# Half-query units and paired keys in the attention stage, reordered local blocks

## The chip, the cores and the metric

The kernel runs on the eight cores of one Trainium2 chip. Each core gets the same weights and its own 512 tokens of 128 channels; the cores exchange nothing. A core has five engines with queues of their own, which wait for each other by semaphores: TensorE (PE, with its weight loads, PEld), VectorE (DVE), ScalarE (ACT), GpSimd (POOL) and the queue that issues DMAs (SP). The metric is the device time of one execution on the slowest core, in microseconds.

## The reference

Four parts follow each other on one activation `x`, each normalised by `_layernorm` (those lines of the reference, and the glue between the parts, are left out here). Attention with 16 heads of 8 channels over 512 tokens:

```python
q = (hidden_states @ Wq.T + bq).reshape(b, s, HEADS, HEAD_DIM)   # k and v likewise
q = q * SCALE
scores = jnp.einsum('bqhd,bkhd->bhqk', q, k)
probs = jax.nn.softmax(scores.astype(jnp.float32), axis=-1).astype(scores.dtype)
out = jnp.einsum('bhqk,bkhd->bqhd', probs, v).reshape(b, s, d)
return out @ Wo.T + bo
```

Then two layers of local attention (8 heads of 64 channels, windows of 64 tokens that see themselves and the window before), each with a gated feed-forward part:

```python
q = l2norm(q) * qs
k = l2norm(k) * ksc
q, k = rotary_xpos(q, k)
o = local_attention(q, k, v)
x = x + o.transpose(0, 2, 1, 3).reshape(b, n, INNER) @ wo
...
h = a * jax.nn.gelu(g, approximate=False)
x = x + h @ w2 + b2
```

Last a delta-rule mixer over chunks of 32 tokens and a gated feed-forward part with integer weights.

## The kernel before

The program is written out by hand: each engine has a list of instructions in a fixed order, and semaphores count what is done. The order is that of the Python loops in `attention_block`, `local_block` (called for both layers) and `delta_block`; nothing is scheduled by a planner. Between the blocks all engines meet.

*Attention.* Heads go in four groups of four (`NGROUP`, `GH`). `q` and `k` are split into a high and a low part (`qh`, `ql`, `kh`, `kl`), so that a matmul in the fast float format keeps their precision, and `group` (two matmuls over 32 rows, L252 and L254) spreads a group's four heads over the 128 rows of the array. ScalarE copies the result to `qg`, and to `kz`, where each head's rows lie among zeros; POOL clears `kz` at the start. `score` (L279) makes the scores of 128 queries against 512 keys of a head; DVE reduces them to the negative maximum (`maxima`, L488). When a group's 16 scores are through, POOL splits the maxima in three bf16 parts (L473 to L479), TensorE turns them into rows beside q (`turn_max`, L290) and ScalarE copies the whole as `qx` (L417). `exponent` (L303) computes the scores again, transposed (128 keys against 512 queries) with the maximum already subtracted, ScalarE takes exp (L413), and `weigh` (L314) multiplies four heads' probabilities with the values, four matmuls of 32 columns side by side. `turn_out` (L323) and `finish` (L496, L497) bring the result back and divide.

One loop over `SLOTS` steps orders all of this. Step n has score n, the exponent of step n - `LAG` (`LAG = GSTEPS + 6`, that is 22), every fourth step a weigh. There are 64 scores and 64 exponents. So 22 steps have scores alone, 42 have both, and 22 have exponents alone. PSUM has eight banks: three for scores, three for exponents (six from the last score on), one for the output and one for turned data.

*Norms.* `TokenNorm.of` takes statistics of four tiles of 128 tokens (L145, L148), adds epsilon (L150) and computes the reciprocal root by `rsqrt_steps`: eight dependent DVE instructions (L104 to L111). It is used eight times: at the start of attention and at its end, at the start of local block 0, at the end of local block 1, and four times in the delta block (x, y, d, z).

*Local block.* For each of four tiles of 128 tokens: projection (`project`, L642), rotation by three DVE products (L969, L975) and a POOL addition (L934), squares on ScalarE, their sums (L980), `roots` (L616, then the eight steps; on DVE for tiles 0 and 1, on POOL for tiles 2 and 3, `POOL_ROOTS = 2`), a POOL multiplication of k (L941), turning of q and k (`turn_qk`, L662), copies to `qz` (two of 64 rows, L852, each head's rows among zeros) and `kT`, scores (`score`, L689, 16 matmuls over 128 rows into 64 columns), maxima (L988), exp (L867), turning of the probabilities (L698) and their copy (L875), `weigh` (L713), scaling (L1005), turning, a ScalarE copy (L880), the output projection (L729) and the residual. The order of these per engine is written out at the end of each engine's function.

`keep_warm` (L179) issues matmuls whose result nobody reads, at fixed places and in fixed numbers.

## Time and profile before

| | |
|---|---|
| runs | 356.95, 354.97 and 356.05 us, median 356.05 |
| profiled execution | span 354.7 us on the slowest core (core 1), 350.6 us on the fastest |
| what lies around the span | 1.35 us, the median less the span (no separate time of this execution is shown) |
| busy, share of the span | PE 293.3 us, 83%; PEld 59%; DVE 227.6 us, 64%; ACT 155.2 us, 44%; POOL 26% |
| mean granted TensorE clock by core | 0.856 to 0.884 of 2.4 GHz |
| stages (start to start) | attention 0 to 109.0, local block 0 to 184.3, local block 1 to 253.9, delta to 354.7 |

The page lists for each engine how long it was busy, in forty slices of the span how busy each was and which clock TensorE was granted, then the costliest groups of instructions by line. The chain of waits that ended last covers the delta stage alone here. A matmul in plain fp32 has two records, one in the fast format (fp32r) or in bf16 has one; records of successive matmuls overlap, so a stream is priced by the distance between starts.

### The profile page before, as it was taken

How to read it: one execution, taken by the hardware profiler on the slowest of the kernel's cores; microseconds unless marked ns; L12 is line 12 of the kernel's file. 1: busy time of each engine (PE TensorE's matmuls, PEld its weight loads, DVE VectorE, ACT ScalarE, POOL GpSimd, SP SyncE). 2: the span in 40 equal slices, each digit the busy share in tenths (PEclk: the TensorE clock that was granted, in tenths of full speed). 3: DMA queues.
4: the chain of work that ended last, by engine and by line, in shares of the span. 5: the costliest groups of instructions: out<-in, count | busy, mean ns of one | idle time of the engine just before them, and what ended most of it. 6: DMA issues, size and time to landing. Idle time of an engine off the chain costs nothing. (4 is left out here: it accounts for less than half of the span.)

```text
span 354.7 us, 7008 instructions; the slowest of 8 cores (350.6 to 354.7 us)
## 1 busy us (share of the span) xinstructions
PE 293.3 (83%) x2700; PEld 210.3 (59%) x2700; DVE 227.6 (64%) x674; ACT 155.2 (44%) x289; POOL 93.1 (26%) x141
## 2 busy tenths in 40 slices
...
GB/s 97 254 278 21 2 0 1 2 0 0 2 0 72 172 204 0 2 3 2 0 0 56 50 2 0 2 2 0 3 2 2 2 1 2 4 4 2 3 0 30
DMA packets 10625, 11.31 MB, mean 32 GB/s; under 512 B 4704, under 2 KB 7648, under 8 KB 10592
## 3 DMA queue, kind: packets, MB, share of 16 engines
...
q14 instruction: 12, 0.10, 0.1%
...
## 5 line engine op out<-in xcount | busy, mean ns | idle before, releaser
L179 PE MATMUL ps<-ident 128*128 128x128 f32 x358 | 49.4, 302 | 10.1 <-DMA ident<-in_ident 3.8
L179 PEld LDWEIGHTS ps<-ident 128*128 128x128 f32 x358 | 47.4, 216 | 10.9 <-issue 7.0
L488 DVE TENSOR_REDUCE a_negm<-ps 128x1 f32<-128x512 f32 x64 | 40.7, 684 | 17.9 <-PE ps L279 17.8
L413 ACT ACTIVATE a_prob<-ps 128x512 f32<-128x512 f32 x64 | 34.2, 601 | 14.1 <-PE ps L303 13.8
L279 PE MATMUL ps<-a_kz,a_qg 128*128 128x512 f32 x64 | 31.2, 531 | 0.9 <-ACT a_kz L405 0.9
L303 PE MATMUL ps<-a_qx,a_kz 128*128 128x512 f32 x64 | 24.6, 420 | 0.0
L867 ACT ACTIVATE b_prob<-ps,b_low_scaled,b_root 128x128 f32<-128x128 f32 x64 | 23.2, 475 | 2.3 <-DVE b_low_scaled L989 2.3
L279 PEld LDWEIGHTS ps<-a_kz,a_qg 128*128 128x128 f32 x64 | 14.3, 239 | 16.0 <-DVE a_negm L488 9.3
L934 POOL TENSOR_TENSOR b_rot<-b_rot,b_swap 128x1024 f32<-128x1024 f32 x8 | 18.8, 2354 | 18.0 <-DVE b_swap L975 18.0
L473 POOL CAST a_m_pad<-a_negm 128x16 bf16<-128x16 f32 x4 | 1.0, 255 | 66.3 <-DVE a_negm L488 66.3
L314 PE MATMUL ps<-a_prob,a_va 128*32 128x512 f32 x128 | 17.0, 605 | 0.7 <-ACT a_prob L413 0.7
L689 PE MATMUL ps<-b_kT,b_qz 128*64 128x128 f32 x256 | 17.0, 289 | 0.0
L642 PE MATMUL ps<-b_wqkv,b_h_in 128*128 128x512 f32 x32 | 16.0, 635 | 0.5 <-ACT b_h_in L887 0.2
L689 PEld LDWEIGHTS ps<-b_kT,b_qz 128*64 128x64 f32 x256 | 15.0, 146 | 2.0 <-issue 2.0
L303 PEld LDWEIGHTS ps<-a_qx,a_kz 128*128 128x128 f32 x64 | 11.9, 195 | 6.8 <-ACT a_prob L413 5.2
L988 DVE TENSOR_REDUCE b_low<-ps 128x8 f32<-128x1024 f32 x8 | 9.7, 1219 | 6.6 <-PE ps L689 3.6
L405 ACT ACTIVATE a_kz<-ps,a_ones_rows 32x512 fp32r<-32x512 f32 x16 | 10.9, 679 | 5.6 <-PE ps L254 5.3
L1455 ACT ACTIVATE c_uw<-ps 128x256 f32<-128x256 f32 x4 | 1.5, 384 | 26.9 <-PE ps L1308 26.9
L969 DVE TENSOR_TENSOR b_rot<-ps,b_direct 128x1024 f32<-128x1024 f32 (+1 forms) x10 | 10.1, 1007 | 4.9 <-PE ps L642 4.5
L662 PE MATMUL ps<-ident,b_rot 128*128 128x128 f32 x64 | 9.5, 296 | 4.4 <-POOL b_rot L941 4.4
L1233 PE MATMUL ps<-c_w_taps,c_xp 128*128 128x256 f32 (+1 forms) x64 | 12.8, 367 | 0.1
L852 ACT ACTIVATE b_qz<-ps 64x512 f32<-64x512 f32 x16 | 9.5, 592 | 7.9 <-PE ps L662 7.6
...
## 6 DMA issues: line engine op xcount, KB each, us to landing
...
```

Of the source, the lines that this page charges most:

```text
L179: pe.matmul(m.ps[:, bank, 0:P], m.ident[:], m.ident[:], start=True, stop=True)
L279: pe.matmul(ps[:, SC + i % 3, :], qg[:, g, tile(qt)], kz[:, g, j, :], start=True, stop=True).then_inc(s.scored, 1)
L303: pe.matmul(ps[:, bank, :], kz[:, g, j, tile(kt)], qx[:, g, :], start=True, stop=True).then_inc(s.e_ready, 1)
L314: last = pe.matmul(ps[rows(j, QUAD), OUT, :], va[:, kt, GH * g + j, :], prob[:, q % 3, j, :], start=kt == 0, stop=kt == NT - 1)
L405: act.activation(kz[own, g, j, :], ps[own, STACK + 1, :], ACT.Identity, bias=m.ones_rows[own, 0:1]).then_inc(s.groups_done, 1)
L413: act.activation(prob[:, q % 3, j, :], ps[:, exponent_bank(e)[0], :], ACT.Exp).then_inc(s.exp_done, 1)
L488: dve.tensor_reduce(negm[:, g, qt, j:j + 1], ps[:, SC + i % 3, :], AX.X, ALU.max, negate=True).then_inc(s.maxed, 1)
L642: last = pe.matmul(ps[:, bank + i, :], h_in[:, tile(t)], w.wqkv[:, i * INNER:(i + 1) * INNER], start=True, stop=True)
L689: last = pe.matmul(ps[64 * half:64 * half + 64, SC(t) + a, tile(c)], qz[:, t % 2, a, c, 64 * half:64 * half + 64], kT[:, c, lo:lo + 2 * WI ...
L867: last = act.activation(prob[:, t % 2, a, c, :], scores(t)[:, at, :], ACT.Exp, bias=low_scaled[:, t % 2, at:at + 1], scale=root[:, t, head ...
L934: pool.tensor_tensor(rot[:, t, :, :], rot[:, t, :, :], swap[:, t % 2, :, :], ALU.add).then_inc(s.added, 1)
L1233: last = pe.matmul(to, xp[:, at:at + P], w.taps[:, k, columns], start=k == 0, stop=k == TAPS - 1)
```

## The change

In words, by part:

- *Attention units.* The loop works in eight units (`UNITS`) of half a group's queries. `LAG` falls from 22 to 14 steps: 14 with scores alone, 50 with both, 14 with exponents alone. A unit's exponent is two matmuls of 256 queries, for two key tiles, each with its own weights, into the halves of one bank; exp still takes 128x512. The weigh of a block has eight matmuls of 256 columns instead of four of 512. Maxima are split, turned and copied per unit, eight times half as wide.
- *Paired keys.* Two scores fill two banks and DVE reduces both in one instruction. Four banks hold two such pairs; three hold exponents, groups and maxima in turn; one the output.
- *Key copies.* Group 0: two by DVE, two by ScalarE. Group 1: four by ScalarE. Groups 2 and 3: one ScalarE copy of 128 rows to `kg` and four DMAs each into `kz`.
- *Start.* Weights for q and k come first and have a semaphore of their own; the scaling of q is put into the weights; `ql` and `kl` are each one DVE instruction from PSUM; POOL clears a quarter of `kz` before the first norm and the rest behind it. Eight warming matmuls instead of 13 ahead of the turning, three behind it, six behind the first groups, one each at steps 0, 2 and 14.
- *End.* The folding of the feed-forward biases is spread over steps 66 to 71 with `start_y`, which puts the output bias into the PSUM banks that the output projection adds to, so that the norm reads y from PSUM; the turned output is copied in halves by ScalarE and DVE. The preparation of the local tables on POOL is spread over the units.
- *Norms.* In all eight `TokenNorm`s the eight DVE steps become one POOL `tensor_tensor` with `ALU.pow` and exponent -0.5. The roots inside the local blocks and in the delta scan keep their steps.
- *Local block.* q is copied once (`qT`), and scores are 64-row matmuls on the rows of the head. The output copies move from ScalarE to DVE. The last tile's exp, turning, copy and weigh go in two halves. `POOL_ROOTS = 3`. The orders of DVE, TensorE and ScalarE are rearranged.

The diff, cut to its core:

```diff
+def rsqrt_power(pool, m, ready, done, v, y):
+    pool.wait_ge(ready, 1)
+    pool.tensor_tensor(y, v, m.minus_half[:].to_broadcast([P, v.shape[-1]]), ALU.pow).then_inc(done, 1)
...
-        rsqrt_steps(dve, c, self.var[:], self.root[:], self.tmp[:])
+        dve.tensor_scalar(self.var[:], self.mean_var[:, :, 1], LN_EPS, None, ALU.add).then_inc(self.var_done, 1)
+        dve.wait_ge(self.root_done, 1)
...
-    GSTEPS = NT * GH
-    STEPS = NGROUP * GSTEPS
-    LAG = GSTEPS + 6
-    GROUP_SLOT = (None, 4, 9, 14)
+    UNITS = 2 * NGROUP
+    USTEPS = NT // 2 * GH
+    STEPS = UNITS * USTEPS
+    LAG = USTEPS + 6
+    Q_SLOT, K_SLOT = (None, 2, 6, 10), (None, 4, 8, 12)
+    max_slot = lambda v: USTEPS * v + LAG - 2
+    turn_slot = lambda g: LAG + 2 * USTEPS * g + USTEPS + 14
...
+            def scores(p):
...
+                if k >= 2:
+                    pe.wait_ge(s.dve_served, k - 1)
+                for i in range(2):
+                    out = ps[:, SC + 2 * (k % 2) + i, :]
+                    pe.matmul(out, qg[:, g, tile(qt)], kz[:, g, j + i, :], start=True, stop=True).then_inc(s.scored, 1)
...
-                pe.matmul(ps[:, bank, :], kz[:, g, j, tile(kt)], qx[:, g, :], start=True,
-                          stop=True).then_inc(s.e_ready, 1)
+                pe.wait_ge(s.act_served, k - 2)
+                for i in range(2):
+                    last = pe.matmul(ps[:, EX + k % 3, half(i)], kz[:, g, j, tile(2 * pair + i)],
+                                     qx[:, v, :], start=True, stop=True)
+                last.then_inc(s.e_ready, 1)
...
+                if n < STEPS and n % 2 == 0:
+                    scores(n // 2)
+                if n in (0, 2, LAG):
+                    keep_warm(m, pe, OUT, 1, HALF)
+                if 0 <= n - LAG < STEPS:
+                    exponent(n - LAG)
+                q, u = divmod(n - LAG - WEIGH_LAG, GH)
+                if u == WEIGH_AT and 0 <= q < BLOCKS - 2:
+                    weigh(q)
+                if STEPS + 2 <= n < STEPS + 8:
+                    fold_bias(2 * (n - STEPS - 2))
...
-                dve.tensor_reduce(negm[:, g, qt, j:j + 1], ps[:, SC + i % 3, :], AX.X, ALU.max,
-                                  negate=True).then_inc(s.maxed, 1)
+                dve.tensor_reduce(negm[:, g, qt, j:j + 2], ps[:, bank:bank + 2, :], AX.X, ALU.max,
+                                  negate=True).then_inc(s.dve_served, 1)
...
-            pool.memset(kz[:].bitcast(F32), 0.0).then_inc(s.set_pool, 1)
+            pool.memset(kz[:, 0, :, :].bitcast(F32), 0.0).then_inc(s.zeroed, 1)
+            norm.invert(m, pool)
+            pool.wait_ge(s.xn_done, NT)
+            for g in range(1, NGROUP):
+                pool.memset(kz[:, g, :, :].bitcast(F32), 0.0).then_inc(s.zeroed, 1)
...
-    POOL_ROOTS = 2
+    POOL_ROOTS = 3
...
-                                             qz[:, t % 2, a, c, 64 * half:64 * half + 64], kT[:, c, lo:lo + 2 * WIN],
+                                             qT[own, t % 2, c, 64 * half:64 * half + 64], kT[own, c, lo:lo + 2 * WIN],
...
+                if t == NT - 1:
+                    pe.wait_ge(s.exp_half, 1)
+                    for c in range(4):
+                        last = pe.transpose(ps[:, SC(t), tile(c)], prob[:, t % 2, 0, c, :], m.ident[:])
+                    last.then_inc(s.turned_half, 1)
...
             turn_qk(0)
+            score(0)
             project(3)
-            score(0)
...
-            roots(dve, chain, rsqrt_steps, root_t[:, 0, :], 0)
             dve.wait_ge(s.squared, 2)
-            products(1)
+            rotate(1)
+            roots(dve, chain, rsqrt_steps, root_t[:, 0, :], 0)
+            rotate_swapped(1)
             sum_squares(1)
-            roots(dve, chain, rsqrt_steps, root_t[:, 1, :], 1)
             dve.wait_ge(s.squared, 3)
-            products(2)
+            rotate(2)
+            roots(dve, chain, rsqrt_steps, root_t[:, 1, :], 1)
+            maxima(0)
+            rotate_swapped(2)
             sum_squares(2)
-            maxima(0)
```

How the change moves instructions, at three places. TensorE in attention while scores run alone, before (L279 is a score, L252 and L254 a group's pair):

```order
L279 MATMUL ps<-a_kz,a_qg 128x512 x3
L252 MATMUL ps<-a_qh,a_sel_fast 128x512
L254 MATMUL ps<-a_ql,a_sel_fast 128x512
L279 MATMUL ps<-a_kz,a_qg 128x512 x2
L252 MATMUL ps<-a_kh,a_sel_fast 128x512
L254 MATMUL ps<-a_kl,a_sel_fast 128x512
L279 MATMUL ps<-a_kz,a_qg 128x512 x3
```

The same stretch after (L320 a score, L283 and L284 a group's pair, L330 the turning of a unit's maxima, L190 a warming matmul, L342 an exponent's matmuls):

```order
L320 MATMUL ps<-a_kz,a_qg 128x512 x2
L283 MATMUL ps<-a_qh,a_sel_fast 128x512
L284 MATMUL ps<-a_ql,a_sel_fast 128x512
L320 MATMUL ps<-a_kz,a_qg 128x512 x2
L283 MATMUL ps<-a_kh,a_sel_fast 128x512
L284 MATMUL ps<-a_kl,a_sel_fast 128x512
L283 MATMUL ps<-a_qh,a_sel_fast 128x256
L284 MATMUL ps<-a_ql,a_sel_fast 128x256
L330 MATMUL ps<-ident_bf,a_m_pad 128x128 x2
L320 MATMUL ps<-a_kz,a_qg 128x512 x2
L190 MATMUL ps<-ident 128x128
L342 MATMUL ps<-a_qx,a_kz 128x256 x4
```

Scores now stand in pairs with one half of a group between two pairs, and the first exponent follows 16 scores with all of the groups ahead of it.

DVE in a local block around the roots of tile 0, before (L969 and L975 are the rotation's products, L980 the sum of squares, L616 the lower bound of the sums):

```order
L980 TENSOR_REDUCE b_sums<-b_sq 128x16
L616 TENSOR_SCALAR b_sums<-b_sums 128x16
L104 TENSOR_SCALAR b_root<-b_sums 128x16
L105 TENSOR_TENSOR b_root_t<-b_root 128x16
L106 TENSOR_TENSOR b_root_t<-b_root_t,b_sums 128x16
L107 SCALAR_TENSOR_TENSOR b_root_t<-b_root_t 128x16
L108 SCALAR_TENSOR_TENSOR b_root<-b_root_t,b_root 128x16
L109 TENSOR_TENSOR b_root_t<-b_root 128x16
L110 SCALAR_TENSOR_TENSOR b_root_t<-b_root_t,b_sums 128x16
L111 SCALAR_TENSOR_TENSOR b_root<-b_root_t,b_root 128x16
L969 TENSOR_TENSOR b_rot<-ps,b_direct 128x1024
L975 TENSOR_TENSOR b_swap<-ps,b_swap 128x16x32 x2
```

and after (L1097 and L1108 the products, L1118 the sum, L740 the lower bound):

```order
L1118 TENSOR_REDUCE b_sums<-b_sq 128x16
L1097 TENSOR_TENSOR b_rot<-ps,b_direct 128x1024
L740 TENSOR_SCALAR b_sums<-b_sums 128x16
L104 TENSOR_SCALAR b_root<-b_sums 128x16
L105 TENSOR_TENSOR b_root_t<-b_root 128x16
L106 TENSOR_TENSOR b_root_t<-b_root_t,b_sums 128x16
L107 SCALAR_TENSOR_TENSOR b_root_t<-b_root_t 128x16
L108 SCALAR_TENSOR_TENSOR b_root<-b_root_t,b_root 128x16
L109 TENSOR_TENSOR b_root_t<-b_root 128x16
L110 SCALAR_TENSOR_TENSOR b_root_t<-b_root_t,b_sums 128x16
L111 SCALAR_TENSOR_TENSOR b_root<-b_root_t,b_root 128x16
L1108 TENSOR_TENSOR b_swap<-ps,b_swap 128x16x32 x2
```

One product of the next tile now stands between the sum and the roots, and the other two behind the roots.

POOL at the start, before (`a_kz` the keys among zeros, `a_m_pad` the parts of the maxima):

```order
L461 MEMSET a_va 128x2048
L463 MEMSET a_va 128x64
L464 MEMSET a_m_pad 128x2048
L465 MEMSET a_kz 128x8192
L473 CAST a_m_pad<-a_negm 128x16
```

and after:

```order
L556 MEMSET minus_half 128x1
L557 MEMSET a_va 128x2048
L559 MEMSET a_va 128x64
L560 MEMSET a_kz 128x2048
L135 ISA
L135 TENSOR_TENSOR a_norm_root<-a_norm_var,minus_half 128x4
L565 MEMSET a_kz 128x2048
L567 MEMSET a_m_pad 128x2048
L565 MEMSET a_kz 128x2048 x2
```

The large clearing of `a_kz` is cut in four, and three quarters of it stand behind the norm's power.

## Rows read from the trace of the kernel before

**Rows 1.** Busy time of each engine by stretch, clock and DMA at the end.
```profile
0.00:23.36 23.36, 13.43 (x48) 9.67 (x49) 12.73 (x28) 5.11 (x8) 10.77 (x8) 0.84 0.68 197
23.36:44.16 20.80, 20.77 (x40) 10.03 (x41) 13.01 (x21) 12.49 (x19) 1.00 (x4) 0.50 0.19 57
44.16:80.20 36.04, 34.62 (x177) 18.50 (x175) 27.30 (x47) 23.18 (x45) 2.03 (x8) 0.96 0.00 1
80.20:97.70 17.50, 15.59 (x91) 5.57 (x89) 1.68 (x4) 13.66 (x27) 11.01 (x14) 1.00 0.00 1
97.70:109.00 11.30, 8.59 (x52) 6.92 (x48) 6.41 (x42) 3.90 (x8) 0.00 (x0) 0.85 0.00 0
109.00:184.30 75.30, 63.24 (x532) 46.84 (x532) 52.46 (x124) 38.86 (x73) 36.61 (x57) 0.93 0.23 54
```
**Rows 2.** Timeline of the start: start us, length us, engine, line, operation.
```profile
3.78 5.72 PE L179 MATMUL ps<-ident 128*128 128x128 f32 x26 [3.78 <-DMA ident<-in_ident]
...
4.43 6.92 POOL L465 MEMSET a_kz<- 128x8192 f32 x1
...
5.38 6.00 DVE L150 TENSOR_SCALAR a_norm_var<-a_norm_mean_var 128x4 f32<-128x4 f32 x1
...
23.39 3.25 PE L279 MATMUL ps<-a_kz,a_qg 128*128 128x512 f32 x5 [0.86 <-ACT a_kz L405]
```
**Rows 3.** Timeline, TensorE, scores alone: one period.
```profile
31.59 0.79 PE L252 MATMUL ps<-a_qh,a_sel_fast 32*128 32x512 f32 x1
...
35.04 1.65 PE L279 MATMUL ps<-a_kz,a_qg 128*128 128x512 f32 x3
...
36.62 0.79 PE L252 MATMUL ps<-a_qh,a_sel_fast 32*128 32x512 f32 x1
```
**Rows 4.** Timeline, TensorE, both kinds; the last row groups 43 to 97.
```profile
49.66 0.50 PE L279 MATMUL ps<-a_kz,a_qg 128*128 128x512 f32 x1
...
52.73 0.50 PE L279 MATMUL ps<-a_kz,a_qg 128*128 128x512 f32 x1
...
54.10 0.50 PE L252 MATMUL ps<-a_qh,a_sel_fast 32*128 32x512 f32 x1
...
54.96 0.48 PE L303 MATMUL ps<-a_qx,a_kz 128*128 128x512 f32 x1
...
L303 PEld LDWEIGHTS ps<-a_qx,a_kz 128*128 128x128 f32 x64 | 11.9, 195 | 6.8 <-ACT a_prob L413 5.2
```
**Rows 5.** Timeline, ScalarE, exponents alone.
```profile
91.67 4.96 ACT L413 ACTIVATE a_prob<-ps 128x512 f32<-128x512 f32 x9 [0.57 <-PE ps L303]
```
**Rows 6.** The L616 lines of its own view (ns min/median/max); L934 and L988 grouped.
```profile
L616 DVE TENSOR_SCALAR b_sums<-b_sums x4: 1301/1304/1314, 122.5 to 198.0; 128x16 f32<-128x16 f32 x4
...
L934 POOL TENSOR_TENSOR b_rot<-b_rot,b_swap 128x1024 f32<-128x1024 f32 x8 | 18.8, 2354 | 18.0 <-DVE b_swap L975 18.0
...
L988 DVE TENSOR_REDUCE b_low<-ps 128x8 f32<-128x1024 f32 x8 | 9.7, 1219 | 6.6 <-PE ps L689 3.6
```
**Rows 7.** Timeline, local block 1, last tile and the end.
```profile
226.09 2.90 ACT L867 ACTIVATE b_prob<-ps,b_low_scaled,b_root 128x128 f32<-128x128 f32 x8
...
232.59 0.69 DVE L1005 TENSOR_TENSOR b_o<-ps,b_rden 128x512 f32<-128x512 f32 x1 [0.56 <-issue]
...
248.38 1.95 PE L179 MATMUL ps<-ident 128*128 128x128 f32 x16
```
**Rows 8.** Groups of 43 to 97: POOL's small subtraction.
```profile
L475 POOL TENSOR_TENSOR a_left<-a_negm,a_m_pad 128x16 f32<-128x16 f32 x3 | 0.7, 231 | 0.2
```
**Rows 9.** Timeline, DVE, the norm of local block 0.
```profile
110.56 0.33 DVE L150 TENSOR_SCALAR b_norm_var<-b_norm_mean_var 128x4 f32<-128x4 f32 x1
110.92 0.97 DVE L104 TENSOR_SCALAR b_norm_root<-b_norm_var 128x4 int32<-128x4 int32 x1
```
**Rows 10.** Timeline, TensorE, delta's warming matmuls.
```profile
329.18 8.90 PE L179 MATMUL ps<-ident 128*128 128x128 f32 x60
```
**Rows 11.** Timeline, ScalarE, copies of the folded weights.
```profile
105.18 1.60 ACT L454 ACTIVATE b_w_folded<-ps 128x341 f32<-128x341 f32 x3 [0.41 <-PE ps L392]
```

646 lines of the change are left out of this document (377 added, 269 removed).

## The prediction

> **What bounds the kernel now.** I read the stages first [rows 1], then each stage in order of time, since a chain that ended last covers only its last stage. The profiled execution spans 354.7 us on the slowest core; the three runs shown have a median of 356.05, so 1.35 us lie around the span, and I add them at the end. The attention stage takes 109.0 us [rows 1], the two local blocks 75.3 and 69.6, the delta stage 100.8. In attention four stretches have four different limits.
>
> Start: a 6.92 us POOL memset of `a_kz` begins at 4.43, and a DVE TENSOR_SCALAR on four columns takes 6.00 us, from 5.38 until that memset ends [rows 2]; the next one on four columns takes 0.17. The first score starts at 23.39.
>
> Scores alone (23.36 to 44.16): TensorE has work all the time at a granted clock of 0.50, 1.2 GHz [rows 1]. A period of 5.03 us (31.59 to 36.62) holds five scores and two group matmul pairs [rows 3]. Scores follow each other at 0.43, so a group pair with the change of shape before and after it costs (5.03 - 5 x 0.43)/2 = 1.44.
>
> Both kinds together: four scores, four exponent matmuls and one weigh take 3.07 us at 2.4 GHz (49.66 to 52.73) [rows 4]. 512-column matmuls follow at 0.235, the weigh takes 1.1 with its waits, a turning of the maxima 0.9 (54.10 to 54.96, and the wait for the change of shape ahead of it). For 16 steps: 32 x 0.235 + 4 x 1.1 + 0.93 + 0.8 for turning the output = 13.7, or 0.85 a step; 42 steps in 36.04, the first 1.7 us of it lost to the low clock. TensorE bounds it; DVE is busy 27.3 of 36 and ScalarE 23.2 [rows 1].
>
> Exponents alone (22 steps, to 97.7): ScalarE needs 0.545 each (4.96 for nine) [rows 5], and the turning of the last group's maxima stops it, so 17.5 us go by. Then 11.3 us of serial ends [rows 1].
>
> In a local block DVE sets the first half: the sixteen-column TENSOR_SCALAR ahead of the square roots takes 1.30 us in each of tiles 0 and 1 instead of 0.2, beside a POOL addition of 2.36 [rows 6]. Its second half is the chain of tile 3 [rows 7].
>
> **The change, part by part.**
>
> *Start.* POOL clears only a quarter of `a_kz` before the normalisation (6.92/4 = 1.7, done near 4.5), so the 6.00 us op falls back to 0.17. The eight steps of the square root (0.196 each, 1.57) become a POOL power. No row shows a power. Lower bound: POOL's 128x16 subtraction, 0.23, plus two handovers of 0.1 = 0.43. Upper bound: its 1024-column addition takes 2.36, so a column costs (2.36 - 0.23)/1008 = 2.1 ns [rows 6, 8]; a hundred times that for four columns is 0.85, with base and handovers 1.3. I take 0.65, nearer the subtraction: 0.9 gained where a norm is on the path, with 1.1 and 0.3 as the ends. TensorE: eight warming matmuls from 3.78 at 0.44 (13 in 5.72 [rows 2]) end at 7.3, four transposes 8.6, copy of xnT 9.3, three more warmings 9.9, then q. If the clock has risen by then (it does so near 9.3 in the present run, at the end of the same unbroken run of warming matmuls, and falls again in the hole behind them), q and k take 1.7 and not 3.7. Then kh 0.68, kl 0.69, the group pair 0.9, two DVE key copies 1.4 in parallel to ScalarE's two, and seven handovers: the first score near 16.4. **-7.0.**
>
> *Scores alone.* 14 steps instead of 22 precede the first exponent. DVE reads two banks in one reduction; its nearest row is the 128x1024 reduction of the local block, 1.22 us [rows 6], against 2 x 0.63. At 2.4 GHz a pair of scores (0.47) and a group pair (near 0.9) are TensorE's 1.4 at most, so the seven pairs go by DVE's 1.2 or slightly over: 8.5 us instead of 20.8. ScalarE's group copies (0.60 + 4 x 0.70 + 0.60 + 0.70 + 0.60 + 0.70 + 0.4 = 6.4) fit beside; the DMAs of keys for groups 2 and 3 are wanted only at step 32. **-12.3**, and nearly all of this depends on the clock (rival 1).
>
> *Together.* Now 50 steps. The exponent becomes two 256-column matmuls, each with its own weights. No row shows that shape: below it lies 2 x 0.107 = 0.215, half of a 512-column stream of 0.215 twice; above it the 0.195 of a weight load that is not hidden at all, 2 x 0.195 = 0.39 [rows 4]. Warming matmuls with a load for each record go at 0.122 (16 records in 1.95 us [rows 7]), the nearest row: 0.25. The weigh has 16 records instead of 8 and the same columns: 1.1 to 1.4, I take 1.2. The maxima are turned per unit, half as wide, 0.6 each. Sum over steps 14 to 63: 50 x 0.25 + 25 x 2 x 0.235 + 11 x 1.2 + 6 x 0.6 + 2 x 0.55 = 42.2. DVE needs 25 x 1.2 + 1 = 31, ScalarE 50 x 0.52 + 12 x 0.4 = 31: both have room.
> The Trainium skill (TensorE: Matmul & The Clock Gate, section LDWEIGHTS) says a load takes its columns at 1.2 GHz, 107 ns here. By it the exponent would stay at 0.215 and the stretch with its tail be 2.2 us shorter; no run of the present kernel shows the shape.
>
> *Tail.* 14 exponents, ScalarE's 0.545 each plus 1.2 of copies, 8.8. TensorE has more: 14 x 0.25 + 5 x 1.2 (weighs at steps 65, 69, 73, 75, 77) + 0.6 + 0.55 + the folded biases 2.7 (24 records, 97.68 to 101.2 now less what stands between, in future between exponents) + 1.7 for the new bias matmuls = 15.0, and 0.7 for the last. So 42.2 + 15.7 = 57.9 for what takes 53.5 now (44.16 to 97.7): **+4.4**. The halves cost here; their gain is the shorter lead and tail.
>
> *End.* The four y additions go (0.88), the norm loses 0.9, turning and copying in halves 0.6, half a weigh and copy 0.7. But ScalarE's four folded copies end at 106.78 [rows 11], 3.6 us after y's last matmul, and its normalisation queues behind them, so 0.9 of this stays unused. The waits to the next block remain. The four gains are 3.1 together, less that 0.9: **-2.2**, 11.3 becomes 9.1.
>
> *Local blocks.* Block 0: the norm's 0.33 and 0.97 [rows 9] lose 1.0 of port waiting (POOL now inverts first, then clears) and 0.9 of steps, and the shorter hole on TensorE (111.4 to 113.7) should keep the clock that reads 0.50 at 116 to 118: -0.9. **-2.8.** The middle, both blocks: by moving one product between the sum of squares and the roots, the POOL add is over before the TENSOR_SCALAR, 1.1 saved in tiles 0 and 1. exp(0) comes some 4 us earlier. Tile 2's roots move from POOL (3.5 us) to DVE (1.9, and 0.2 for the clamp), so its key is ready earlier and DVE's list longer. Tile 3's roots stay on POOL behind an addition that waits for a product that now stands later; following both lists by these durations I get its key turned only 0.5 to 1 earlier. Behind that, one q copy of 0.60 instead of two saves 0.6, the K=64 scores use four quarters and not two (1.97 to about 1.0; 1.97 if they don't run together), and the halves of the last tile hide half of exp (1.45) behind turn and copy, against 0.4 of extra fixed cost. From exp(3)'s end to scale_out is now 3.6 (228.99 to 232.59) [rows 7], then 2.3. Moving the output copies to DVE costs DVE 4 x 0.6, in its gaps of some 9 us. Together 2.0 a block, ends 0.5 and 3.5: **-4.0.**
>
> *Other norms.* Block 1's and delta's first and last are on the path: 3 x 0.9 = **-2.7**. Delta's y and d norms gain nothing: 60 records of warming matmuls run 329.18 to 338.08 [rows 10], and the first tile to turn is ready at 337.6; TensorE isn't free earlier.
>
> Sum: -7.0 - 12.3 + 4.4 - 2.2 - 2.8 - 4.0 - 2.7 = -26.6. 354.7 - 26.6 = 328.1 of span, **329.5 us** of time.
>
> **Rivals.**
> 1. *The clock stays at 1.2 GHz while scores run alone.* For: it did so for 23 us with TensorE busy throughout. In the new order TensorE will wait for DVE even more. Against: it starts that stretch dense and warm, and after 46 the clock holds through gaps (60 to 62 has 1.3 busy of 2). Price: 14 x 0.43 + 6 x 1.44 + 3 x 0.44 = 16.0 instead of 8.5, and 1.7 at the start of the mixed stretch: +9.2, 338.7. The slowest core decides, so one cold core is enough. Chance 0.28.
> 2. *The halves cost their loads in full.* 64 exponents x (0.39 - 0.25) = +9, 338.5. For: 0.195 a load, and no row shows a stream of 256 columns under a load. Against: the warming matmuls' 0.122. Chance 0.12.
> 3. *Slower: the power on POOL.* Six of the eight powers are on the path. From about 26.6/6 = 4.4 us more than I take, thus 5.1 each, the whole gain is gone; at 7 each it is 329.5 + 6 x 6.35 = 367.6. For: no row shows its price. Against: four columns only. Chance 0.05, of which 0.02 is near 5 each, where nothing can be told.
> 4. *The local blocks give nothing* (the POOL roots of tile 3 remain the bound, or holes cool the clock): +5, 334.5. Chance 0.10.
>
> **How the numbers follow.** My forecast 0.45, with its own range 324 to 334 (the ends of the power, the halves and the local blocks, not all at once). Range of all: 321 (loads wholly hidden -2.2, local blocks at 3.5 each -3, power at its lower end -1, and 2 of a faster tail) to 342 (rival 1 or 2 with a little of 4). 0.5% (1.8 us) is what a measurement of this kernel tells from no change. Faster 0.95: the forecast and rivals 1, 2 and 4; within 0.5% 0.02 and slower 0.03, both from rival 3.
>
> **What would show it.** First score at 16.4 and first exponent matmul at 25 from the start of the span; granted clock 1.00 (rival 1: 0.50) between them; exponent matmuls 0.125 apart in a pair (rival 2: 0.195); a step of both kinds at 0.85; attention ending near 92; POOL's power at 0.2 to 0.5; no 1.30 us TENSOR_SCALAR; the score group of a local tile near 1.0; delta's warming matmuls still ending where the turn begins. I would be wrong if the first exponent comes at 31 or later, or if DVE's pair reduction took well over 1.22.

## The result, and the profile after

The changed kernel takes 340.37 us (median of four runs, 339.84 to 341.55), the kernel before 355.83 (354.97 to 356.95) beside it: ratio 0.9565, 95% interval 0.9539 to 0.9591. It is faster, as forecast, and the time lies in the range of 321 to 342; but the gain is 15.5 us where 26.3 were forecast, and the time is 10.9 above the point of 329.5. It is also outside the 324 to 334 that the forecast gave itself; it lies in the whole range only because that range reached up for rival 1 or 2 with a little of 4.

The profiled execution spans 339.7 us on the slowest core, 4. The cores now lie further apart than before (332.4 to 339.7), so I read a second one, core 1:

```profile
core 1: 332.4 us, clock 0.914
core 4: 339.7 us, clock 0.882
```

Busy time by stretch on core 4, to set beside [rows 1] (length, busy time of PE, PEld, DVE, ACT, POOL with instruction counts, granted clock, DMA share, GB/s). The stretches are: start, scores alone, both kinds, exponents alone, end, local block 0, local block 1, delta:

```profile
0.00:15.59 15.59, 11.31 (x54) 8.80 (x55) 5.52 (x17) 6.55 (x12) 11.98 (x13) 1.00 0.62 175
15.59:27.72 12.13, 12.13 (x39) 6.34 (x39) 8.43 (x8) 6.43 (x11) 0.89 (x4) 0.76 0.84 265
27.72:73.89 46.17, 45.58 (x360) 31.17 (x359) 30.64 (x29) 29.08 (x60) 13.23 (x33) 0.95 0.03 9
73.89:90.52 16.63, 15.63 (x147) 10.76 (x146) 1.98 (x15) 9.21 (x19) 2.84 (x5) 1.00 0.01 2
90.52:100.44 9.92, 6.46 (x25) 4.42 (x25) 4.30 (x19) 3.29 (x8) 1.04 (x1) 0.82 0.00 0
100.44:173.78 73.34, 60.37 (x533) 44.77 (x533) 51.27 (x130) 33.52 (x67) 33.78 (x45) 0.91 0.19 55
173.78:241.25 67.47, 53.30 (x515) 38.50 (x515) 48.77 (x132) 34.10 (x68) 19.93 (x29) 0.98 0.07 15
241.25:339.70 98.45, 79.64 (x1254) 69.87 (x1254) 60.45 (x251) 18.56 (x38) 12.48 (x13) 0.74 0.02 5
```

The same view of attention on core 1:

```profile
15.63:25.55 9.92, 9.82 (x38) 5.09 (x38) 8.67 (x8) 6.34 (x11) 0.88 (x4) 1.00 0.89 285
25.55:69.90 44.35, 43.75 (x358) 29.57 (x358) 30.16 (x29) 28.86 (x60) 13.18 (x33) 1.00 0.07 16
69.90:86.58 16.68, 15.68 (x147) 10.74 (x146) 2.04 (x15) 9.28 (x19) 2.83 (x5) 1.00 0.01 2
86.58:96.52 9.94, 6.46 (x26) 4.35 (x25) 4.30 (x19) 3.30 (x8) 1.04 (x1) 0.83 0.00 0
```

Put beside the forecast, stage by stage (us; "before" is the core of [rows 1]):

| stage | before | forecast | after, core 4 | after, core 1 |
|---|---|---|---|---|
| start | 23.4 | 16.4 | 15.6 | 15.6 |
| scores alone | 20.8 | 8.5 | 12.1 | 9.9 |
| both kinds, and exponents alone | 53.5 | 57.9 | 62.8 | 61.0 |
| end | 11.3 | 9.1 | 9.9 | 9.9 |
| local block 0 | 75.3 | 70.5 | 73.3 | 71.0 |
| local block 1 | 69.6 | 66.7 | 67.5 | 67.6 |
| delta | 100.8 | 99.0 | 98.5 | 97.3 |
| span | 354.7 | 328.1 | 339.7 | 332.4 |

Of the 11.6 us by which core 4 misses the forecast, 8.5 are in attention and 2.8 in local block 0. Cores 1 and 4 run the same instructions, yet 7.3 us lie between them. Here TensorE's timeline in the scores alone, first of core 1, then of core 4 (start, length, engine, line, operation):

```profile
20.46 0.73 PE L320 MATMUL ps<-a_kz,a_qg 128*128 128x512 f32 x2
21.12 0.49 PE L283 MATMUL ps<-a_kh,a_sel_fast 32*128 32x512 f32 x1
21.78 0.73 PE L320 MATMUL ps<-a_kz,a_qg 128*128 128x512 f32 x2
22.45 0.49 PE L283 MATMUL ps<-a_qh,a_sel_fast 32*128 32x512 f32 x1
23.10 0.74 PE L320 MATMUL ps<-a_kz,a_qg 128*128 128x512 f32 x2
```

```profile
20.44 0.73 PE L320 MATMUL ps<-a_kz,a_qg 128*128 128x512 f32 x2
21.10 0.49 PE L283 MATMUL ps<-a_kh,a_sel_fast 32*128 32x512 f32 x1
21.76 1.15 PE L320 MATMUL ps<-a_kz,a_qg 128*128 128x512 f32 x2
22.84 0.79 PE L283 MATMUL ps<-a_qh,a_sel_fast 32*128 32x512 f32 x1
```

Up to 21.8 both cores go alike, a pair of scores and a group pair every 1.32 us. Then core 4's clock falls to 0.50, 1.2 GHz, in the middle of dense work, and stays there to about 32. In this execution four of the eight cores (3, 4, 5, 7) fell there, core 2 at a later place, and three (0, 1, 6) not at all in the first 80 us. Their spans are 336.1 to 339.7, 338.9, and 332.4 to 333.0.

What TensorE does while both kinds run, on core 1, to set beside [rows 4]:

```profile
33.00 1.07 PE L348 MATMUL ps<-a_prob,a_va 128*32 128x256 f32 x16
34.57 0.99 PE L342 MATMUL ps<-a_qx,a_kz 128*128 128x256 f32 x4
36.39 0.29 PE L330 MATMUL ps<-ident_bf,a_m_pad 128*128 128x128 bf16 x2
37.13 1.07 PE L348 MATMUL ps<-a_prob,a_va 128*32 128x256 f32 x16
40.22 1.07 PE L348 MATMUL ps<-a_prob,a_va 128*32 128x256 f32 x16
```

Four steps without a turn of the maxima take 3.09 us (37.13 to 40.22), four with one 4.13 (33.00 to 37.13).

POOL's power, and what it costs DVE in attention's first normalisation:

```profile
5.54 1.01 POOL L135 TENSOR_TENSOR a_norm_root<-a_norm_var,minus_half 128x4 f32<-128x4 f32 x1 [1.02 <-DVE a_norm_var L157]
```

```profile
5.22 0.17 DVE L157 TENSOR_SCALAR a_norm_var<-a_norm_mean_var 128x4 f32<-128x4 f32 x1
6.58 1.11 DVE L615 TENSOR_SCALAR a_xn<-x,a_norm_mean_var,a_norm_root 128x128 f32<-128x128 f32 x4 [1.20 <-POOL a_norm_root L135]
```

The small TENSOR_SCALAR is back at 0.17, but the power takes 1.01 us for four columns (1.01 to 1.04 in the eight places where it stands).

The last tile of local block 0 on core 1, which begins at 96.52: ScalarE, TensorE and DVE. It answers to [rows 7].

```profile
138.22 2.92 ACT L996 ACTIVATE b_prob<-ps,b_low_scaled,b_root 128x128 f32<-128x128 f32 x8 [1.83 <-DVE b_low_scaled L1127]
143.38 1.09 ACT L1008 ACTIVATE b_pT<-ps 128x512 f32<-128x512 f32 x2 [2.24 <-PE ps L822]
```

```profile
136.56 0.66 PE L857 MATMUL ps<-ident,b_o 128*128 128x128 f32 x4
138.84 1.16 PE L863 MATMUL ps<-b_wo,b_oT 128*128 128x128 f32 x8 [1.62 <-DVE b_oT L1113]
142.22 0.63 PE L857 MATMUL ps<-ident,b_o 128*128 128x128 f32 x4 [1.14 <-DVE y L1151]
142.68 0.60 PE L822 MATMUL ps<-ident,b_prob 128*128 128x128 f32 x4
143.12 0.60 PE L827 MATMUL ps<-ident,b_prob 128*128 128x128 f32 x4
```

```profile
136.76 1.23 DVE L1126 TENSOR_REDUCE b_low<-ps 128x8 f32<-128x1024 f32 x1 [1.16 <-issue]
138.10 0.69 DVE L1113 COPY b_oT<-ps 128x512 f32<-128x512 f32 x1
141.18 0.69 DVE L1145 TENSOR_TENSOR b_o<-ps,b_rden 128x512 f32<-128x512 f32 x1 [2.40 <-issue]
146.20 0.66 DVE L1145 TENSOR_TENSOR b_o<-ps,b_rden 128x512 f32<-128x512 f32 x1
```

The first half of the probabilities is ready near 139.7, half-way through ScalarE's eight exponentials, and the second at 141.14. Both halves are turned back to back at 142.68 and 143.12 (L822, L827), long after either was ready. The waits ahead of them run back as a chain: the output of tile 1 is turned at 136.56; its copy is now DVE's (L1113) and stands in DVE's list behind the maxima of tile 3, so it starts at 138.10; tile 1's projection (L863) waits for it, tile 2's weighing stands behind that projection though its own data is ready, tile 2's scaling (141.18) waits for the weighing, and tile 2's turned output (142.22) for the scaling and the residual. So from the end of the exponentials to the last scaling there are 5.06 us (141.14 to 146.20), where the kernel before had 3.6.

### The profile page after: what moved, and what is told of

Same layout as the page of the kernel before. It is cut to its first block and busy times, and to the rows that moved or that the text cites. A ratio compares the mean times of both kernels' runs of the same rounds, so it can differ in the third digit from the quotient of the medians.

```text
span 339.7 us, 7397 instructions; the slowest of 8 cores (332.4 to 339.7 us)
## 1 busy us (share of the span) xinstructions
PE 284.4 (84%) x2920; PEld 214.6 (63%) x2920; DVE 211.4 (62%) x598; ACT 140.8 (41%) x279; POOL 96.2 (28%) x141
## 3 DMA queue, kind: packets, MB, share of 16 engines
q1 hardware_dynamic: 10832, 11.13, 11.6%
## 5 line engine op out<-in xcount | busy, mean ns | idle before, releaser
L190 PE MATMUL ps<-ident 128*128 128x128 f32 x372 | 53.3, 306 | 8.8 <-DMA ident<-in_ident 3.6
L190 PEld LDWEIGHTS ps<-ident 128*128 128x128 f32 x372 | 50.9, 220 | 10.6 <-issue 6.6
L599 DVE TENSOR_REDUCE a_negm<-ps 128x2 f32<-128x1024 f32 x32 | 38.5, 1222 | 19.2 <-PE ps L320 18.8
L342 PE MATMUL ps<-a_qx,a_kz 128*128 128x256 f32 x128 | 25.9, 313 | 1.5 <-ACT a_prob L497 1.0
L342 PEld LDWEIGHTS ps<-a_qx,a_kz 128*128 128x128 f32 x128 | 20.8, 202 | 6.1 <-ACT a_prob L497 3.4
L320 PE MATMUL ps<-a_kz,a_qg 128*128 128x512 f32 x64 | 24.4, 466 | 0.3 <-DVE a_kz L628 0.2
L348 PE MATMUL ps<-a_prob,a_va 128*32 128x256 f32 x256 | 17.9, 385 | 0.0
L320 PEld LDWEIGHTS ps<-a_kz,a_qg 128*128 128x128 f32 x64 | 10.8, 210 | 7.2 <-issue 5.9
L863 PE MATMUL ps<-b_wo,b_oT 128*128 128x128 f32 x64 | 10.2, 307 | 4.0 <-DVE b_oT L1113 3.6
L1097 DVE TENSOR_TENSOR b_rot<-ps,b_direct 128x1024 f32<-128x1024 f32 (+1 forms) x10 | 10.1, 1007 | 3.7 <-PE ps L766 2.9
L863 PEld LDWEIGHTS ps<-b_wo,b_oT 128*128 128x128 f32 x64 | 8.6, 208 | 5.8 <-DVE b_oT L1113 5.5
L1383 PEld LDWEIGHTS ps<-c_w_taps,c_xp 128*128 128x128 f32 x64 | 11.1, 219 | 1.4 <-ACT c_xp L1612 0.4
L1745 DVE TENSOR_TENSOR c_w_eye_u<-c_w_eye_u,c_rank 128x60 f32<-128x60 f32 (+18 forms) x55 | 11.4, 242 | 0.2
```

The lines of the kernel that those rows point to most:

```text
L190: pe.matmul(m.ps[:, bank, at:at + P], m.ident[:], m.ident[:], start=True, stop=True)
L320: pe.matmul(out, qg[:, g, tile(qt)], kz[:, g, j + i, :], start=True, stop=True).then_inc(s.scored, 1)
L342: last = pe.matmul(ps[:, EX + k % 3, half(i)], kz[:, g, j, tile(2 * pair + i)], qx[:, v, :], start=True, stop=True)
L348: return pe.matmul(ps[rows(j, QUAD), OUT, 0:HALF], va[:, kt, GH * (v // 2) + j, :], prob[:, q % 3, j, half(i)], start=kt == 0, stop=kt == ...
L599: dve.tensor_reduce(negm[:, g, qt, j:j + 2], ps[:, bank:bank + 2, :], AX.X, ALU.max, negate=True).then_inc(s.dve_served, 1)
L863: last = pe.matmul(ps[:, OUT, 0:P], oT[:, c, tile(t)], w.wo[:, c, :], start=c == 0, stop=c == 3)
```

## The experiments

There are twelve runs, four at a time on one chip, each group with the kernel before beside it. On these three chips a part of the cores, in most executions, shows a granted clock of 0.81 through the local blocks (experiment 9), and an execution with such cores is some 6 to 8 us longer; so stages are compared between cores of like clock. "An execution without 0.81 in the local blocks" is read from its cores' mean clocks, all above 0.86. That says nothing of the delta stage: there some cores show 0.81 for 54 to 69 us, in the first profile of the kernel before (cores 2 and 3) as in experiments 1, 2, 4, 11 and 12, and need 100.4 to 102.5 us for it. The middle of delta in that first profile of the kernel before, on core 2 and then on core 0:

```profile
272.23:299.54 27.31, 26.59 (x344) 25.86 (x339) 22.70 (x117) 3.02 (x9) 4.42 (x4) 0.81 0.01 1
```

```profile
272.27:296.17 23.90, 20.90 (x250) 20.45 (x238) 22.58 (x115) 2.30 (x7) 4.41 (x4) 1.00 0.01 2
```

"All at 1.00" below means a core whose granted clock reads 1.00 over the whole stage.

**1, e1_after: the changed kernel again.** No edit.

> The changed kernel itself once more, as the base for the runs beside it. Theory A (part of the missing gain is the granted clock, which differs from core to core while scores run alone): again some cores keep 1.00 between the first score and the first exponent and need about 10 us for it, others fall to 0.50 and need about 12, and the cores that fell have the long spans; ratio near 0.957. Rival B (the cold stretch of the first profile was an accident of that execution): all cores alike this time, and the time nearer 333.

Measured: 351.17 us (349.86 to 354.48) beside 364.4 for the kernel before, ratio 0.9615 (0.9583 to 0.9648). One core fell to 0.50 in the scores alone (attention 100.4), one later at 76 (99.4); the six others needed 94.7 to 96.5. So which cores cool changes from execution to execution, and a cold stretch of 10 us costs a core's attention 4 to 5.5 us (one of 7 us, in the first profile, 2.4 to 2.9): theory A holds, but with fewer cores than I expected. The longest spans, though, belong to cores at 0.81 in the local blocks.

**2, e2_warm: warming matmuls among the scores.**

```diff
-                if n in (0, 2, LAG):
+                if n in (0, 2, 4, 6, 8, 10, 12, LAG):
                     keep_warm(m, pe, OUT, 1, HALF)
```

> Five more pairs of warming matmuls between the scores while they run alone, 0.25 us of TensorE each. Theory A: the clock stays at 1.00 on every core up to the first exponent, which comes at about 26.5 on all of them; the slowest core loses the cold stretch (about 4 us) and pays 1: time 3 us below the changed kernel, near 337. Rival B (what cools the clock is not the mix of work in this stretch but the hole ahead of it, at 15.4): the same cores cool as before, and the time is 1 us longer, 341 to 342.

Measured: 353.32 us, ratio 0.9726 (0.9676 to 0.9777), above the first experiment's interval: about 1% slower than the changed kernel. Every core keeps 1.00 there, as theory A said; one of them:

```profile
15.50:26.80 11.30, 11.30 (x49) 6.51 (x49) 8.38 (x7) 6.52 (x11) 0.89 (x4) 1.00 0.69 193
```

Rival B's reason falls, its time is nearest. The stretch costs 1.4 us more than the 9.9 of a warm core, attention is 96.0 to 98.7 on the eight, and all eight cores then show 0.81 through both local blocks (75.0 to 77.3 and 73.9 to 76.6), where in experiment 1 four did. The denser work isn't needed for that: in two of experiment 1's eight executions, 351.29 and 351.05 us, all eight cores have a mean clock under 0.85 too. The like executions here took 353.8 and 355.76. In the profiled one the two longest spans, 352.0 and 350.7 on cores 3 and 2, have 0.81 in delta as well, which takes them 101.1 and 102.0 us. That a warm stretch saves the slowest core anything is not shown.

**3, e3_weigh_first: tile 2 weighed directly behind tile 3's score.**

```diff
             score(3)
+            weigh(2)
             turn_out(1)
             project_out(1)
-            weigh(2)
             turn_out(2)
```

> In the local blocks the weighing of tile 2 stands directly behind the score of tile 3 instead of behind the turning and projection of tile 1. Theory A (TensorE's order holds the two halves of the last tile back: its first half is ready at 43.2 from the block's start, but its turn stands behind the turned output of tile 2, that behind the scaling of tile 2, that behind the weighing of tile 2, and that behind a copy which waits on DVE for the maxima of tile 3): from the end of tile 3's exponentials to the last scaling 2.3 to 3 us instead of 5.06, 2 to 2.7 us less a block, 4 to 5.5 in all, time 335 to 336.5. Rival B (ScalarE's and DVE's own work behind the exponentials, two copies and the denominators, sets it): under 0.5 us a block, no change of the time.

Measured: 346.63 us, ratio 0.9485 (0.9449 to 0.9521), 4.5 us below experiment 1 by the medians. From the end of the exponentials to the last scaling: 3.57 at a clock of 1.00, in both blocks. On cores at 0.81 it is 4.24, where the changed kernel has 5.64 there, and block 1 takes 72.6 to 72.7 on five of the six, where experiment 1 has 75.0 to 76.3. Theory A holds, with 1.5 a block between those two points instead of 2 to 2.7, since tile 2's turned output still stands ahead of the halves. One line of order was worth more than the cut into halves.

**4, e4_steps: the eight DVE steps in every token normalisation.**

```diff
-        dve.tensor_scalar(self.var[:], ..., ALU.add).then_inc(self.var_done, 1)
-        dve.wait_ge(self.root_done, 1)
+        link(dve, c, dve.tensor_scalar(self.var[:], ..., ALU.add))
+        rsqrt_steps(dve, c, self.var[:], self.root[:], self.tmp[:])
...
-        rsqrt_power(pool, m, self.var_done, self.root_done, self.var[:], self.root[:])
```

> Every token normalisation takes its root by the eight DVE steps again, nothing by POOL's power. As predicted before the run of the change (0.9 us less for each of six normalisations on the path): 5.4 us slower than the changed kernel, near 346. By the rows of the changed kernel (power 1.01 us and two handovers, 1.33 us from the variance to the shift instead of 1.78): 0.45 each, 2 to 2.7 us slower, near 343. Rival (POOL's other work, or the waits for it, gives the rest back): no change.

Measured: 354.57 us, ratio 0.9728 (0.9681 to 0.9776): 3.4 us slower than experiment 1 by the medians. In local block 0 it is 1.79 us from the variance to what follows it (97.50 to 99.29), with the power 1.30 (101.88 to 103.18): 0.49 for a normalisation. The second expectation holds; the first, 0.9 each, falls. Six of these on the path make 2.9 of the 3.4; the rest is not resolved, as all eight cores are at 0.81 in this profile too.

**5, e5_after_again: the changed kernel, as base of the next three.** No edit.

> The changed kernel again, base for the three beside it. In the run before, cores whose granted clock read 0.81 through the first local block and the second needed 75.2 us for the second, those at 1.00 67.4. Theory C (the 0.81 belongs to the chip and the moment, not to the kernel): whatever cores show 0.81 here need 75 to 76 for the second local block, the others 67.4, and the attention stage is 94.7 to 95.5 where its clock is 1.00 throughout, on every chip. Rival (the stages' lengths wander for another reason): no such two values.

Measured: 347.65 us (340.04 to 354.35); the one execution without 0.81 in the local blocks took 340.04, as in the first measurement. Local block 1 took 74.98 and 76.63 on the cores at 0.78 and 0.77, and 67.4 to 68.5 on the six others. Attention all at 1.00: 95.03, 95.14, 95.22, and one of 95.63. Theory C's two values are there.

**6, e6_one_stream: one matmul of 512 columns for each exponent.**

```diff
-                for i in range(2):
-                    last = pe.matmul(ps[:, EX + k % 3, half(i)], kz[:, g, j, tile(2 * pair + i)],
-                                     qx[:, v, :], start=True, stop=True)
-                last.then_inc(s.e_ready, 1)
+                pe.matmul(ps[:, EX + k % 3, :], kz[:, g, j, tile(2 * pair)], qg[:, g, :], start=True,
+                          stop=True).then_inc(s.e_ready, 1)
```

> The two 256-column matmuls of an exponent become one of 512 columns with one load of weights (the halves' own keys and queries are left out, the copy of the whole query group is streamed: the values are not those of the reference, sizes of all else as before). As predicted for the change (0.25 for the pair against 0.235 for a stream of 512): 64 x 0.015, 1 us less. Rival 2 of the prediction (each half costs its load in full, 0.39): 64 x 0.155, 10 us less. From the changed kernel's rows (eight exponents and eight scores, two weighings and a turn in 7.22 us): the pair stands at 0.26, so 1 to 1.6 us less, all of it in the stretch up to the last score, where TensorE is the bound.

Measured: 350.37 us (347.78 to 353.25), each execution with cores at 0.81 in the local blocks, so the stage decides. Attention all at 1.00 takes 94.80, 95.14, 95.61 and 95.83: the same as experiment 5. The weighings of TensorE's timeline stand where they stood in the changed kernel (there 33.00, 37.13, 40.22):

```profile
32.98 1.07 PE L346 MATMUL ps<-a_prob,a_va 128*32 128x256 f32 x16
37.09 1.07 PE L346 MATMUL ps<-a_prob,a_va 128*32 128x256 f32 x16
40.18 1.07 PE L346 MATMUL ps<-a_prob,a_va 128*32 128x256 f32 x16
```

Four steps take 3.09 either way, and TensorE is the bound either way: between 26.0 and 68.7 it is busy 42.10 of 42.70 us in both. The two halves with a load each cost nothing over one stream; the 10 us of rival 2 are refuted, and so is my own 1 us.

**7, e7_last_whole: the last tile in one piece again.**

```diff
-                if t == NT - 1:
-                    pe.wait_ge(s.exp_half, 1)
-                    for c in range(4):
-                        last = pe.transpose(ps[:, SC(t), tile(c)], prob[:, t % 2, 0, c, :], m.ident[:])
-                    last.then_inc(s.turned_half, 1)
                 pe.wait_ge(s.exp_done, t + 1)
-                for a in range(t == NT - 1, 2):
+                for a in range(2):
...
```

> The last tile's probabilities in the local blocks turned, copied and weighed in one piece again. As predicted for the change (the halves hide half of the exponentials' 2.9 us for 0.4 of fixed cost): 1 us slower a block, 2 in all. Theory A (in the changed kernel both halves are turned back to back long after the exponentials have ended, so they hide nothing): no slower, 0 to 0.4 us faster or slower in all; from the end of the exponentials to the last scaling 5.0 to 5.3 as with halves.

Measured: 348.11 us (347.4 to 348.61) beside the 347.65 of experiment 5. Local block 1 at a clock of 0.99 takes 67.47, as the changed kernel's 67.39 and 67.47; exponentials' end to last scaling 5.10. Theory A holds: in the changed kernel the halves hide nothing. (At 0.81 the halves hide a little: 5.88 without them, 5.64 with them in experiment 5.)

**8, e8_halves_free: experiment 3, and the halves' way cleared.**

```diff
...
             turn_out(1)
             project_out(1)
+            turn_half()
             turn_out(2)
             turn_probs(3)
-            project_out(2)
             weigh(3)
+            project_out(2)
...
             copy_out(2)
-            statistics(1)
             denominators(3)
-            residual(2)
-            statistics(2)
             scale_out(3)
+            statistics(1)
+            residual(2)
             copy_out(3)
+            statistics(2)
```

> On top of the earlier weighing of tile 2: TensorE turns the first half before tile 2's output and weighs the last tile before it projects tile 2; DVE takes the denominators and the scaling of the last tile before the statistics and residual of the tiles ahead. Theory A (it was the order, not the halves' own cost): from the end of tile 3's exponentials to the last scaling 2.6 to 3.0 us instead of 5.06 (3.57 with the earlier weighing alone), so 1.5 to 2 % faster than the changed kernel, 5 to 6 us. Rival B (the residual of tile 2, now later, holds the turn of the last output back): not faster than the earlier weighing alone, which was 4.5 us below the changed kernel.

Measured: 342.69 us beside 347.65, 5.0 less; its one execution without 0.81 in the local blocks took 335.03 beside 340.04, again 5.0 less. ScalarE and DVE on core 5, whose local block 0 begins at 96.88:

```profile
138.56 2.91 ACT L999 ACTIVATE b_prob<-ps,b_low_scaled,b_root 128x128 f32<-128x128 f32 x8 [1.82 <-DVE b_low_scaled L1130]
141.32 0.64 ACT L1011 ACTIVATE b_pT<-ps 128x512 f32<-128x512 f32 x1
```

```profile
143.81 0.69 DVE L1148 TENSOR_TENSOR b_o<-ps,b_rden 128x512 f32<-128x512 f32 x1
```

The first half is copied at 141.32, before the exponentials end at 141.47, and the last scaling comes 2.34 after that end, instead of 5.06. That is the 2.3 of my prediction, with an order in which it can happen. On core 4 block 0 takes 70.38 at a clock of 0.98, where experiment 5 has 72.0 at 0.98, and block 1 65.44 at 1.00, where the changed kernel has 67.4 at 0.99: 1.6 and 1.9 us less. At 0.81 block 1 takes 72.4 instead of 75.0. Rival B falls.

**9, e9_before_again: the kernel before, for its trace.** No edit.

> The kernel before, for its trace beside the three others. Theory C (the granted clock of 0.81 belongs to the chip and the moment): cores that show 0.81 through the second local block need 7 to 8 us more for it than the 68.5 of the first profile, in this kernel too; the attention stage stays at 108 to 109. Rival D (only the changed kernel, whose attention runs warm throughout, draws the 0.81): no core of this kernel shows it.

Measured: 362.84 us. Local block 1 on core 0 and on core 2:

```profile
181.26:249.74 68.48, 55.90 (x514) 41.59 (x515) 48.97 (x127) 39.38 (x75) 23.25 (x42) 1.00 0.07 14
```

```profile
185.75:259.07 73.32, 65.27 (x514) 49.03 (x515) 48.90 (x127) 39.37 (x75) 23.30 (x42) 0.81 0.06 14
```

The same instructions take 4.8 us longer at 0.81, and DVE's busy time is equal. Cores 2, 3, 6 and 7 show it (73.3 to 74.7), the others 68.5 to 69.3; attention is 108.1 to 109.1 on all. Theory C holds, rival D falls: the 0.81 isn't the change's doing. I had expected 7 to 8 us more, the changed kernel's price; here it is 4.8 to 6.2.

**10, e10_cold_start: almost no warming ahead of the first score.**

```diff
-            keep_warm(m, pe, spare, 8)
+            keep_warm(m, pe, spare, 1)
...
-            keep_warm(m, pe, spare, 3)
+            keep_warm(m, pe, spare, 1)
...
-            keep_warm(m, pe, spare, 6)
+            keep_warm(m, pe, spare, 1)
```

> Of the warming matmuls ahead of the first score one each remains in the three places (8, 3 and 6 before). Rival 1 of the prediction in full (the clock stays at 1.2 GHz from the start through the scores alone): that stretch 16 us where it was 10.0 warm and 12.1 on the slowest core of the changed kernel, the first score 2 to 3 us later, attention near 106 on every core instead of 95 to 100. Theory A (the dense work that follows warms the clock within some microseconds whatever came before): the stretch 10 to 13, attention under 101.

Measured: 351.15 us in its one execution, attention from 96.1 to 109.5 over the cores. The scores alone on core 6:

```profile
17.36:34.20 16.84, 16.84 (x38) 8.65 (x39) 8.57 (x7) 6.42 (x11) 0.88 (x4) 0.50 0.59 175
```

That is rival 1 in full, 16.84 where I had worked out 16.0, and cores 0, 2 and 5 nearly so (15.2 to 15.4 us at mean clocks of 0.56 and 0.57); the four others keep 1.00 and need 9.9. Neither statement holds for every core: the cold state is possible, and without the warming matmuls falls on some cores only. Core 6's attention is 13.4 us longer than that of core 4, which is warm throughout, but not all of that is rival 1: 7.0 are this stretch and 1.1 the next (44.4 against 43.3), while 4.8 come from a second cold stretch behind the last score. Five of the eight cores have that one here, and core 2 of the changed kernel's first profile had it too. The slowest decides.

**11, e11_bias_moved: the folded biases out of attention's tail.**

```diff
-                if STEPS + 2 <= n < STEPS + 8:
-                    fold_bias(2 * (n - STEPS - 2))
...
             if first:
-                keep_warm(m, pe, IDLE, WARM_Y)
+                for at in range(6 * L1):
+                    ...
+                    last = pe.matmul(ps[0:rows, TK, at:at + 1], wl.w1[:, c0:c0 + rows], wl.ln_b[:, 0:1], ...)
+                last.then_inc(s.fold_bias_ready, 1)
+                keep_warm(m, pe, IDLE, 4)
```

> The twelve one-column matmuls of the folded biases leave the end of attention, where they stand between exponents, and take the place of warming matmuls at the start of the first local block; DVE's twelve additions go to a gap there. Theory E (in attention's tail TensorE is the bound, 14 busy of 14 between 76 and 90): with 2.9 us of TensorE's work gone the tail is 1.5 to 2.5 us shorter, attention 93 on a core at 1.00 throughout instead of 95.0, the local block within 0.5 of before. Rival F (ScalarE's exponents or their banks bound the tail): attention unchanged at 94.8 to 95.5.

Measured: 353.3 us over five widely spread executions (339.95 to 363.83); the only one without 0.81 in the local blocks, 339.95, is level with the 340.04 of the changed kernel on another chip. Attention all at 1.00 is 92.73, 92.82, 92.90, 93.07 and 93.13, 2.1 less than experiment 5's: TensorE is the bound of the tail, theory E's first half holds. But the time doesn't follow, for two reasons that the trace shows. Delta takes 100.7 to 102.4 on cores 4 to 7, which show 0.81 there for 54 to 58 us, and 96.0 to 98.5 on the others; the kernel before had such cores too (above), so this isn't the edit's doing. And local block 0 takes 74.2 to 76.5 on cores 0, 5 and 6, which stand at 0.50 for an unbroken 6.8 to 10.2 us at the block's start, and 72.3 to 73.3 on the others. Core 5:

```profile
93.19:100.02 6.83, 6.83 (x36) 6.83 (x36) 2.31 (x14) 0.28 (x2) 2.00 (x4) 0.50 0.41 117
```

In the three profiles of the changed kernel no core of 24 has more than 3.4 us of 0.50 there at once. The warming matmuls that stood in this place, nine in number, of which four are left, are the likely reason; that alone wasn't run.

**12, e12_all: experiments 8 and 11 together.** The edits are those two.

> The earlier weighing with free halves and the moved biases together. They touch different stages, so the sum is expected: per core at a clock of 1.00, attention 93, local blocks 2 us shorter each than in the changed kernel; time 6.5 to 7.5 us below the changed kernel of the same chip, a ratio to the kernel before near 0.937. Rival: the cooler hole or the denser work moves the clock and eats the 2 us of the biases, ratio 0.943 or above.

Measured: 343.97 us (335.17 to 360.99); the two executions without 0.81 in the local blocks took 335.33 and 335.17, beside 356.09, 352.92 and 356.45 of the kernel before on that chip. On core 3 attention is 92.8 and the local blocks 70.5 and 65.4, the stages as expected, and that core spans 324.7. The slowest, core 6, spans 333.5 with 102.4 of it in delta, at 0.81 for 59 us. Cores 0, 2, 4, 5 and 6 have the long cold start of local block 0 again and need 72.0 to 74.7 for it. So the sum reached single cores, not the time: 5 us below the changed kernel, the same as experiment 8 alone. The medians of these two and of the three beside them make a ratio of 0.941, between the two expectations; the cooler hole that the rival named is there.

## Why the prediction was right or wrong

*Start, -7.0: it gave 7.8.* First score at 15.59 against 16.4. The 6.00 op is 0.17 again, [rows 2] answered, and the clock reads 1.00 from 8 us on. The power gave only half of its term, so something else here was priced too dear; I don't resolve which.

*Scores alone, -12.3: right in kind, mis-sized by 3.6 on the slowest core.* Two steps. DVE's pair reduction is 1.222 us as taken, but TensorE, not DVE, sets the pace: 0.66 for two scores and 0.66 for a group pair, 1.32, where I let DVE's 1.2 stand although my own terms for TensorE (0.47 and 0.9) came to more; that is 1.4 (9.92 against 8.5). The other 2.2 are the clock. I gave rival 1 as all or nothing on every core; what happened is some 4 of its 9.2 us on core 4, the coldest of four, and the slowest core's time is the metric. Experiment 10 shows the stretch at 1.2 GHz in full, 16.8 where I had 16.0. With eight cores, a chance per core has to be turned into a chance that at least one is hit.

*Both kinds together, 42.2: mis-sized by 2.1 warm (44.35), with 1.8 more for the cold first four microseconds on core 4.* The exponent pair was too dear, not too cheap. Eight streams at 0.235 and a weighing of 1.21 make the 3.09 of four steps; by my terms they would be 3.14. The failed term is the turning of the maxima: 4.13 - 3.09 = 1.04 instead of 0.6, of which 0.52 is its four matmuls with their change of shape (35.97 to 36.49) and nearly all the rest is TensorE's wait for a free bank one exponent earlier (34.57 to 35.41 for two, 0.84 instead of 0.46; the idle gap in it ends with ScalarE's exponential). At that point ScalarE has just copied a turned output, so this part may belong to that copy and not to the maxima. Six of them make 2.6.

The loads are hidden: 3.09 with two loads, 3.09 with one (experiment 6). The stretch isn't shorter than I took it all the same; an exponent goes at 0.23 in both, and the turns outweigh the difference to my 0.25. The prediction set a rule of the Trainium skill (TensorE: Matmul & The Clock Gate, section LDWEIGHTS) beside this: a load takes its columns at 1.2 GHz, 107 ns for 128. The records of these loads last 188 ns here at a granted clock of 1.00, so the trace doesn't agree on the figure.

*Tail, 15.7: 16.7, mis-sized by 1.0.* TensorE is the bound, as said; experiment 11 takes the 2.9 of the biases away and 2.1 come back.

*End, -2.2: -1.4.* The power's gain is half of what I took, and ScalarE's normalisation queues behind the folded copies, as said.

*Local blocks, -2.8 and twice -2.0: the largest mistake apart from attention.* Block 0's start came out, by terms that offset each other. On core 1, where [rows 1] stand, ScalarE's first squares came 10.22 us from the block's start before and come at 7.16 after, 3.1 instead of the 2.8. The port wait gave its 1.0 (with the power, 2.74 from the variance to what follows it became 1.29), the power 0.45 instead of 0.9, and the clock 1.7 instead of 0.9: core 0, back at 1.00 by then, had 8.56. Compared between cores of like clock (core 0 before; core 1 after for block 0, the cores at 0.99 for block 1) block 0 gained 2.0, 73.0 to 71.0, and block 1 1.1, 68.5 to 67.4, in place of 3.9 (the 4.8 less the clock's 0.9, which core 0 could not gain) and 2.9, the normalisations included: 3.7 are missing. The middle was right at first: the 1.30 TENSOR_SCALAR is 0.30, tile 0's exponentials start 3.7 us earlier in block 0 and 3.1 in block 1 (forecast 4), and tile 3's end 3.5 and 2.0 earlier. The step that failed is "from exp(3)'s end to scale_out is now 3.6, then 2.3". It became 5.06. I let the output copies on DVE hold nobody up, "in its gaps", and did not ask who stands behind the copy: the maxima of tile 3 ahead of it on DVE, and on TensorE a projection, a weighing, a turned output and the two halves behind it. Experiments 3, 7 and 8 show it from three sides: one weighing moved, 3.57; the halves undone, no change; their way cleared, 2.34.

*Other norms, -2.7: mis-sized by half.* The power is 1.01, my upper bound of 1.3 with handovers is what it is (1.29 to 1.36), and a normalisation gains 0.45 to 0.5. Delta's y and d norms gained nothing, as said: the sixty records of warming matmuls start at 314.56 and the turn at 323.29, 8.73 later, and before 329.18 and 337.91, again 8.73 [rows 10]. That delta as a whole came near its forecast (97.3 to 98.5 against 99.0) says little: cores of the kernel before without 0.81 in it need 100.0 to 100.7 in the first profile and 96.8 to 98.8 in experiment 9, a difference that stays unexplained.

*The rivals.* 1 came true in part, 2 is refuted by experiment 6, 3 by the power's 1.0, far from the 5.1 where the gain ends, and of 4 a good part came true (3.7 us of the two blocks' gain stayed away), by the order and not by the reasons named. That the time fell in the range is owed to the width given for these rivals, not to the forecast's own terms.
